# First attention of a fused block: the padded values as stationary operand in four column groups, with the heads turned back by transposes

## The chip, the cores and the metric

One core of one Trainium2 chip. The metric is the device time of one launch in microseconds; times given as a median are of three runs, and the profile is of one further execution. TensorE is called PE, its weight loads PEld, VectorE DVE, ScalarE ACT, GpSimd POOL, SyncE SP.

## The reference, cut to what matters

32 sequences x[t] of 128 rows by 128 features, each with a context ctx[t] of the same shape, go through four parts, each with a residual:

```
x = x + xattn0(layernorm(x), ctx)   # 16 heads of 8 features, rope, softmax over 128 keys
x = x + ffn0(layernorm(x))          # product-key experts: 8 heads, top 16 of 32 x 32 pairs
x = x + xattn1(layernorm(x), ctx)   # 16 heads, keys at strides 1, 2, 4, 8
x = x + ffn1(layernorm(x))          # rows quantised to 8 bits, a 128x128 product
```

The change is in the last steps of xattn0, for each sequence and head h:

```
attn = softmax(Q[h] @ K[h].T / sqrt(8))   # 128 queries x 128 keys
out[:, 8h:8h+8] = attn @ V[h]             # V[h]: 128 keys x 8
xattn0 = out @ W_o.T
```

The kernel keeps the exponentials undivided. V has a ninth column of ones for each head, so the product with it gives the sum of the exponentials too, and one reciprocal and one multiplication divide.

## The kernel before, in words

The 32 sequences ("tiles") are the steps of a software pipeline. In step s every engine works on several tiles at once: the first attention (pieces ending in _a) of tile s-1, the experts (pieces ending in _b, `hidden`, `experts`, `weighted`, `expert_weights`, `feed_forward`, `top_...`, `pairs_...`) of tiles s-2 and s-3, the second attention (_c) of tiles s-3 and s-4, and the last part (_d) of tiles s-5 and s-6. There are 38 steps. Each engine has its own list of pieces, written out by hand with `at(s - k, piece, ...)`; an engine does them in that order, and each piece begins with waits on semaphores that other engines raise. No planner and no due times: the lists are the schedule. All activations stay on chip. SP's queue carries only the load of x (two tiles ahead, after x1 of four tiles before is done), the four loads of the context and the store of the result.

The end of the first attention before the change, in order:

- `weights(t, g)` (PE, L340): four transposes of the exponentials a_p of head group g (four heads) into a PSUM bank, when ACT's `exps` has made them. `take_weights` (ACT, L533 by the helper `copy`) copies the 128x512 result to a_pt in SBUF.
- `weigh(t, g)` (PE, L350): for each of the four heads the stationary operand is a_pt of the head (128 keys x 128 queries), the moving one the 9 columns of a_v (8 of the values, one of ones). Results of the 16 heads stand side by side, 9 columns each, queries on the partitions, in the bank PT. An f32 product appears in the trace as two passes, each with a weight load and a matmul, so a group is eight of each.
- `sums_a` (DVE, L881): the reciprocal of the 16 sums, read from PT; `heads_a` (DVE, L887): the 128 head features times these, from PT to a_o.
- `output_rows_a` (PE, L357) transposes a_o into PT, `take_output_a` (ACT) copies it to a_ot, `output_a` (PE, L362) multiplies by W_o into the bank B0, `add_x1` (DVE, L895) adds the residual.
- Behind it: `stats_b`, `mean_b`, `var_b` (DVE), the root on POOL (`roots_ab`, L734, for this tile and the next one's first norm), `shift_a`, `shift_b` (DVE), the normalised rows on ACT, and their transposes on PE (`rows_a`, L303; `rows_b`, L368). In the next step follow `similarities` (L373), `project_a` (L310) and `rotate_a` (DVE, L870).

Around these stand, on PE: `feed_forward` (L398, 16 passes, needs both halves of b_cg from DVE's `weighted`, L975), `hidden` (L379), `experts` (L388, transposes accumulated into the bank pair H; its first half for head 0 needs ACT's `gelu` 0), `output_rows_c` (L464), `output_c` (L468, L469), `rows_c` (L405, needs ACT's `normalise_c`, which needs DVE's `shift_c`), `queries_c` (L410), `scores_c` (L433) and `scores` (L326, stationary and moving operand on 32 partitions, two row groups). On DVE: `add_x2` (L981, needs `feed_forward`), `heads_c` (c_o), `expert_weights` (L968, one per expert head), `amax_d` (L1047) and `pairs_first` (L939, needs POOL's `candidates`). On POOL: `rotated_a` (L750), `pair_sums` (L757), `candidates` (L780). On ACT: two loads of the function table a step (L539), one for Exp and one for Gelu; the Gelu one stands after the last `take_weights` and before `gelu` 0.

Of the kernel before, what the change touches and what calls it, by code (L numbers as in the profile page):

```python
# [11 lines left out]
P = 128  # L12
HEADS = 16
DK = P // HEADS
VW = DK + 1
GROUP = 4
# [46 lines left out]
def build(nc, x, ctxt, wq0, wk0, wv0, wo0, norm_w, subq, keys, down, up,  # L63
# [3 lines left out]
    def at(t, piece, *which):  # L67

        if 0 <= t < TILES:
            piece(t, *which)  # L70
# [12 lines left out]
    with ExitStack() as stack:  # L83
        def sb(name, shape, dt=F32):
            return stack.enter_context(nc.sbuf_tensor(name, shape, dt))
# [38 lines left out]
        xct = sb("xct", [P, NXCT, 2 * P])  # L124
        a_v = sb("a_v", [P, 2, HEADS, VW])
        a_rope = sb("a_rope", [P, 2, 4 * P])
# [67 lines left out]
        rows_a_at, proj_a_at, values_a_at = M1[:, 0:2 * P], M0[:, :], M1[:, 0:P]  # L194
        weights_a_at, heads_a_at = (M1, M1, B0, M1), PT[:, 0:HEADS * VW]
        out_rows_a_at, out_a_at = PT[:, 0:P], B0[:, 0:P]
# [8 lines left out]
        a_stat a_aggr a_var ab_rstd a_shift a_xn_ready a_tr xct_ready a_proj a_vproj a_vready a_rope_ready  # L205
        a_qk_ready a_kbd_ready a_score a_max a_exp a_ptr a_ptcopy a_pv a_rec_ready a_o_ready a_otr a_ot_ready a_wo x1_ready
        b_stat b_aggr b_var b_shift b_xs_ready b_tr b_xst_ready b_simmm b_sim_ready
# [66 lines left out]
        def _(pe):  # L274
# [68 lines left out]
            def weigh(t, g):  # L343
                pe.wait_ge(S["a_ptcopy"], GROUPS * t + g + 1)
                if g == 0:
                    pe.wait_ge(S["a_vready"], t + 1)
                    freed(pe, ("c_kbd_ready", 1, 1, t - 2), ("c_xt_ready", 1, 1, t - 3), ("a_ot_ready", 1, 1, t - 1), ("a_o_ready", 1, 1, t - 1))
                for j in range(GROUP):
                    h = GROUP * g + j
                    last = pe.matmul(heads_a_at[:, h * VW:(h + 1) * VW], a_pt[:, g, j * P:(j + 1) * P], a_v[:, t % 2, h, :],  # L350
                                     start=True, stop=True)
                last.then_inc(S["a_pv"], 1)

            def output_rows_a(t):
# [126 lines left out]
            for s in range(STEPS):  # L481
# [32 lines left out]
                at(s - 2, hidden, 0)  # L514
                at(s - 1, output_rows_a)
                at(s - 4, output_rows_c)
                at(s - 1, output_a)
                at(s - 2, hidden, 1)
                at(s - 2, experts, 0, (0,))
                at(s - 3, rows_c)  # L520
                at(s - 4, output_c)
                at(s - 3, queries_c)
# [4 lines left out]
        def _(act):  # L527
# [4 lines left out]
            def copy(to, of):  # L532
                return act.activation(to, of, ACT.Copy)  # L533
# [41 lines left out]
            def take_weights(t, g):  # L575
                act.wait_ge(S["a_ptr"], GROUPS * t + g + 1)
                wait(act, S["a_pv"], GROUPS * (t - 1) + g + 1)
                copy(a_pt[:, g, :], weights_a_at[g][:, :]).then_inc(S["a_ptcopy"], 1)

            def take_output_a(t):  # L580
# [97 lines left out]
            for s in range(STEPS):  # L678
# [27 lines left out]
                at(s - 1, take_weights, 2)  # L706
                at(s - 1, take_weights, 3)
                at(s - 2, load_table, ACT.Gelu)
                at(s - 1, take_output_a)
                at(s - 4, take_output_c)  # L710
                at(s - 2, gelu, 0)

        @block.gpsimd
        def _(pool):
            pool.memset(neghalf[:, :], -0.5)
            pool.memset(neground[:, :], -ROUND)
            pool.memset(ones[:, :], 1.0)
            pool.memset(a_v[:, :, :, DK:VW], 1.0)
            pool.memset(c_va[:, :, :, DK:VW], 1.0)
            pool.memset(c_vb[:, :, :, :, :], 0.0)  # L720
            pool.memset(c_p[:, :, W1:2 * P], 0.0).then_inc(S["setup_pool"], 1)
            pool.wait_ge(S["setup_pool"], 1)
            for i, (p0, p1) in enumerate(((0, 64), (64, 96), (96, 128))):
                pool.memset(c_vb[p0:p1, :, :, i, DK:VW], 1.0).then_inc(S["setup_pool"], 1)
                pool.wait_ge(S["setup_pool"], i + 2)
# [82 lines left out]
        def _(dve):  # L808
# [70 lines left out]
            def sums_a(t):  # L879
                dve.wait_ge(S["a_pv"], GROUPS * t + GROUPS)  # L880
                dve.reciprocal(a_rec[:, :], heads_a_at.rearrange("p (h d) -> p h d", d=VW)[:, :, DK])\  # L881
                    .then_inc(S["a_rec_ready"], 1)

            def heads_a(t):
                dve.wait_ge(S["a_rec_ready"], t + 1)
                wait(dve, S["a_otr"], t - 1)
                dve.tensor_tensor(a_o[:, t % 2, :].rearrange("p (h d) -> p h d", d=DK),  # L887
                                  heads_a_at.rearrange("p (h d) -> p h d", d=VW)[:, :, 0:DK],
                                  a_rec[:, :].unsqueeze(2).to_broadcast([P, HEADS, DK]), ALU.mult)\
                    .then_inc(S["a_o_ready"], 1)  # L890
# [186 lines left out]
            for s in range(STEPS):  # L1077
# [41 lines left out]
                at(s, mean_a)  # L1119
                at(s - 1, sums_a)  # L1120
                at(s - 3, mean_c)
                at(s - 1, heads_a)
                at(s - 3, var_c)
                at(s - 2, expert_weights, 1)
                at(s - 5, amax_d)
                at(s - 1, add_x1)
# [45 lines left out]
```

## Time and profile before

| | us |
|---|---|
| median of 3 runs (1064.03 to 1065.96) | 1065.74 |
| the profiled execution | 1061.01 |
| its span in the trace | 1059.2 |
| busy in the span: PE, PEld | 969.0, 802.0 |
| busy in the span: DVE, ACT, POOL | 946.0, 713.9, 781.7 |
| mean granted clock of PE, share of full | 0.945 |

The span is the time from the first to the last instruction of the trace; the rest of the execution's time lies around it. Busy times are of one engine each and overlap. A matmul's busy time includes its way through the array, so successive ones overlap and their starts tell more than their lengths. On DVE and ACT, too, an instruction begins up to 0.1 us before the one ahead has ended. The granted clock tells at which of its two levels, 2.4 GHz (1.00) or 1.2 GHz (0.50), PE ran; a number between is a stretch with both.

### The profile page before, as it was taken

What the parts mean: (1) busy time and instruction counts of PE and PEld (TensorE: products, weight loads), DVE (VectorE), ACT (ScalarE), POOL (GpSimd) and SP (SyncE); (2) the same over time, 40 slices, a digit from 0 to 9 for tenths busy, and PEclk for the clock granted to TensorE, in tenths of its full rate; (3) what the DMA queues carried; (4) which work ended last, traced back from release to release, by engine and by line L of the source; (5) the groups of instructions that cost most, each with busy time, mean ns of one, the idle gap of its engine ahead of it and who ended that gap; (6) DMA issues with size and microseconds to landing.
All of it is one profiled execution on the core that took longest, in us unless ns stands there. A gap on an engine that the chain in (4) does not pass through costs nothing.

```text
span 1059.2 us, 24564 instructions
## 1 busy us (share of the span) xinstructions
PE 969.0 (91%) x7049; PEld 802.0 (76%) x7049; DVE 946.0 (89%) x4669; ACT 713.9 (67%) x2306; POOL 781.7 (74%) x655
## 2 busy tenths in 40 slices
PE   5768999999999999999999999999999999999885
PEld 4547787887778788887778777887778788887673
DVE  3257899999999999999999999999999999999983
ACT  0334777777777777778777677778777777778542
POOL 0045688888888788888888788888888888888841
PEclk9557999999999999999999999999999999999885
DMA  4000000000000000000000000000000000000000
GB/s 139 6 6 6 7 6 2 5 9 10 10 8 9 8 7 4 9 9 9 9 9 9 10 6 4 9 8 10 9 9 9 9 6 5 9 2 4 4 3 10
DMA packets 20405, 11.21 MB, mean 11 GB/s; under 512 B 3889, under 2 KB 20017, under 8 KB 20145
## 3 DMA queue, kind: packets, MB, share of 16 engines
q1 hardware_dynamic: 20272, 9.65, 3.3%
q8 instruction: 58, 0.95, 0.4%
q14 instruction: 75, 0.61, 0.2%
HBM read 7.54 MB, written 2.10 MB: 9 GB/s over the span
## 4 chain that ended last, share of the span: by engine, by line
DVE 43%; PE 31%; issue 12%; POOL 8%; ACT 4%; SPq 1%; DMA 1%; DVEq 0%; POOLq 0%; ACTq 0%
DVE b_w L968 12%; PE PT L350 8%; DVE b_rest L927 7%; PE M L398 5%; POOL ab_r L734 4%; DVE b_top L921 4%; DVE b_top L933 4%; PE SC L326 4%; PE M L340 4%; DVE a_nmax L875 3%; PE H L388 3%; ACT a_p L571 3%; POOL b_sum L757 2%; DVE c_nmax L1006 2%; PE B L340 2%
## 5 line engine op out<-in xcount | busy, mean ns | idle before, releaser
L757 POOL TENSOR_TENSOR b_sum<-b_sim 128x1024 f32<-128x1024 f32 x256 | 483.6, 1909 | 51.5 <-DVE b_w L968 51.5
L968 DVE SCALAR_TENSOR_TENSOR b_w<-b_sum,b_thr 128x1024 f32<-128x1024 f32 x256 | 336.9, 1319 | 5.3 <-PE H L388 2.2
L388 PE MATMUL H<-const,b_w 128*128 128x128 f32 x2048 | 283.6, 278 | 3.7 <-DVE b_w L968 3.3
L388 PEld LDWEIGHTS H<-const,b_w 128*128 128x128 f32 x2048 | 241.6, 146 | 5.4 <-DVE b_w L968 4.7
L571 ACT ACTIVATE a_p<-SC,a_nmax 128x128 f32<-128x128 f32 x512 | 143.1, 384 | 39.2 <-DVE a_nmax L875 39.1
L734 POOL TENSOR_TENSOR ab_r<-ab_var,neghalf 128x2 f32<-128x2 f32 (+1 forms) x33 | 53.1, 1608 | 111.9 <-DVE ab_var L909 85.3
L350 PEld LDWEIGHTS PT<-a_v,a_pt 128*128 128x128 f32 x1024 | 130.6, 200 | 2.5 <-ACT a_pt L533 0.5
L350 PE MATMUL PT<-a_v,a_pt 128*128 128x9 f32 x1024 | 131.8, 257 | 0.0
L780 POOL TENSOR_TENSOR b_cand<-b_top 128x64 f32<-128x64 f32 (+5 forms) x224 | 120.0, 569 | 3.9 <-DVE b_top L933 3.9
L655 ACT ACTIVATE c_p<-SC,c_nmax 128x128 f32<-128x128 f32 (+3 forms) x512 | 111.4, 361 | 1.9 <-DVE c_nmax L1006 1.9
L533 ACT ACTIVATE a_pt<-M 128x512 f32<-128x512 f32 x96 | 57.8, 603 | 53.2 <-PE M L340 53.2
L875 DVE TENSOR_REDUCE a_nmax<-SC 128x4 f32<-128x512 f32 x128 | 84.6, 682 | 9.1 <-PE SC L326 9.0
L326 PE MATMUL SC<-a_kbd,a_qkt 32*128 32x512 f32 x256 | 75.9, 671 | 17.5 <-ACT a_p L571 11.2
L744 POOL TENSOR_TENSOR d_r<-d_r,neghalf 128x1 f32<-128x1 f32 x32 | 44.7, 1397 | 52.1 <-DVE d_r L1038 52.1
L539 ACT ACT_TABLE_LOAD x64 | 82.1, 1283 | 1.1
L927 DVE MATCH_REPLACE8 b_rest<-b_top,b_sim 128x32 f32<-128x32 f32 x512 | 82.9, 183 | 0.0
L379 PE MATMUL H<-b_xst,down_t 128*128 128x128 f32 x512 | 72.7, 287 | 0.0
L340 PEld LDWEIGHTS M<-const,a_p 128*128 128x128 f32 x384 | 44.8, 152 | 35.5 <-issue 25.8
L398 PE MATMUL M<-up_sb,b_cg 128*128 128x128 f32 x512 | 65.9, 283 | 2.9 <-DVE b_cg L975 2.9
L340 PE MATMUL M<-const,a_p 128*128 128x128 f32 x384 | 65.0, 294 | 3.7 <-ACT a_p L571 3.7
L533 ACT ACTIVATE a_ot<-PT 128x128 f32<-128x128 f32 x32 | 8.9, 277 | 85.6 <-PE PT L357 85.6
L379 PEld LDWEIGHTS H<-b_xst,down_t 128*128 128x128 f32 x512 | 65.0, 199 | 0.0
(161 smaller groups left out, 1983.4 us busy)
## 6 DMA issues: line engine op xcount, KB each, us to landing
a_x<-in_x_dram SPq DMA_DIRECT2D x32, 64.0 KB, 2.0
out_dram<-d_out SPq DMA_DIRECT2D x32, 64.0 KB, 1.8
raw<-in_L_ffn_wq_dram SPq DMA_DIRECT2D x1, 1024.0 KB, 5.2
a_ctx<-in_ctx_dram SPq DMA_DIRECT2D x64, 8.0 KB, 1.6
a_ctx<-in_ctx_dram SPq DMA_DIRECT2D x32, 32.0 KB, 2.0
raw<-n_L_ffn_expert_down_dram SPq DMA_DIRECT2D x1, 512.0 KB, 6.8
up_sb<-in_L_ffn_expert_up_dram SPq DMA_DIRECT2D x1, 512.0 KB, 5.5
a_ctx<-in_ctx_dram SPq DMA_DIRECT2D x32, 16.0 KB, 1.7
```

Of the source, the lines that this page charges most:

```text
L326: pe.matmul(SC[:, (g % 2) * 512:(g % 2) * 512 + 512], a_qkt[32 * g:32 * g + 32, t % 2, 0:P], a_kbd[32 * g:32 * g + 32, t % 2, :, :], start ...
L340: last = pe.transpose(weights_a_at[g][:, j * P:(j + 1) * P], a_p[:, g, j * P:(j + 1) * P], ident)
L350: last = pe.matmul(heads_a_at[:, h * VW:(h + 1) * VW], a_pt[:, g, j * P:(j + 1) * P], a_v[:, t % 2, h, :], start=True, stop=True)
L379: last = pe.matmul(H[:, c * P:(c + 1) * P], down_t[:, c, :], b_xst[:, t % 2, :], start=True, stop=True)
L388: last = pe.matmul(H[:, c * P:(c + 1) * P], b_w[:, h % NW, c * P:(c + 1) * P], ident, start=(h == 0 and c % 4 == 0), stop=(h == EH - 1), i ...
L398: last = pe.matmul(ffn_at, b_cg[:, t % 2, c * P:(c + 1) * P], up_sb[:, c, :], start=(c == 0), stop=(c == EC - 1))
L571: last = act.activation(a_p[:, g, j * P:(j + 1) * P], SC[:, sc:sc + P], ACT.Exp, bias=a_nmax[:, t % 2, h:h + 1])
L757: pool.tensor_tensor(b_sum[:, h % NS, :].rearrange("p (i j) -> p i j", j=NKEY), b_sim[:, t % 2, 2 * h, :].unsqueeze(2).to_broadcast([P, NK ...
L780: last = pool.tensor_tensor(to, one, two, ALU.add)
L875: dve.tensor_reduce(a_nmax[:, t % 2, GROUP * g:GROUP * (g + 1)], SC[:, (g % 2) * 512:(g % 2) * 512 + 512].rearrange("p (h k) -> p h k", k= ...
L927: last = dve.match_replace(b_rest[:, i, :], b_top[:, i, 0:8], b_sim[:, t % 2, i, :], LOW)
L968: dve.scalar_tensor_tensor(b_w[:, h % NW, :], b_sum[:, h % NS, :], b_thr[:, t % 2, h:h + 1], b_sum[:, h % NS, :], ALU.is_ge, ALU.mult).the ...
```

## The change

Operands of `weigh` change places. The stationary operand is now a_v of the head, padded with zeros to 32 columns (8 values, one of ones, 23 zeros), and the moving one is a_pt of the head, 128 columns. Head j of a group writes partitions 32j to 32j+31 of PT, group g the columns 128g to 128g+127, so PT holds the heads with the queries along the columns and is full. A new piece on ACT, `take_heads_a`, copies PT (128x512) to a_ht in SBUF, and a new one on PE, `heads_back_a`, transposes its four 128x128 blocks back into PT. `sums_a` and `heads_a` read the same 16 x 9 numbers, now 32 columns apart.

The lists move too. PE: `heads_back_a` stands where `output_rows_a` stood; `output_rows_a`, `output_c` and `output_a` now follow `hidden` 1 and the first half of `experts` 0. ACT: `take_heads_a` goes before the Gelu table load, `take_output_a` behind `gelu` 0. DVE: `sums_a` and `heads_a` go behind `expert_weights` 1.

```diff
-        a_v = sb("a_v", [P, 2, HEADS, VW])
+        a_v = sb("a_v", [P, 2, HEADS, P // GROUP])
+        a_ht = sb("a_ht", [P, GROUPS * P])
...
-        weights_a_at, heads_a_at = (M1, M1, B0, M1), PT[:, 0:HEADS * VW]
+        weights_a_at, heads_a_at = (M1, M1, B0, M1), PT
...
-                    last = pe.matmul(heads_a_at[:, h * VW:(h + 1) * VW], a_pt[:, g, j * P:(j + 1) * P], a_v[:, t % 2, h, :],
-                                     start=True, stop=True)
+
+                    last = pe.matmul(heads_a_at[32 * j:32 * j + 32, g * P:(g + 1) * P], a_v[:, t % 2, h, :],
+                                     a_pt[:, g, j * P:(j + 1) * P], start=True, stop=True)
                 last.then_inc(S["a_pv"], 1)
+
+            def heads_back_a(t):
+                pe.wait_ge(S["a_ht_ready"], t + 1)
+                for g in range(GROUPS):
+                    last = pe.transpose(heads_a_at[:, g * P:(g + 1) * P], a_ht[:, g * P:(g + 1) * P], ident)
+                last.then_inc(S["a_back"], 1)
...
                 at(s - 2, hidden, 0)
-                at(s - 1, output_rows_a)
+                at(s - 1, heads_back_a)
                 at(s - 4, output_rows_c)
-                at(s - 1, output_a)
                 at(s - 2, hidden, 1)
                 at(s - 2, experts, 0, (0,))
+                at(s - 1, output_rows_a)
+                at(s - 4, output_c)
+                at(s - 1, output_a)
                 at(s - 3, rows_c)
-                at(s - 4, output_c)
                 at(s - 3, queries_c)
...
+            def take_heads_a(t):
+                act.wait_ge(S["a_pv"], GROUPS * t + GROUPS)
+                wait(act, S["a_back"], t)
+                copy(a_ht[:, :], heads_a_at[:, :]).then_inc(S["a_ht_ready"], 1)
...
                 at(s - 1, take_weights, 3)
+                at(s - 1, take_heads_a)
                 at(s - 2, load_table, ACT.Gelu)
-                at(s - 1, take_output_a)
                 at(s - 4, take_output_c)
                 at(s - 2, gelu, 0)
+                at(s - 1, take_output_a)
...
-            pool.memset(a_v[:, :, :, DK:VW], 1.0)
+            pool.memset(a_v[:, :, :, :], 0.0)
...
             pool.wait_ge(S["setup_pool"], 1)
+            pool.memset(a_v[:, :, :, DK:VW], 1.0)
...
-                dve.wait_ge(S["a_pv"], GROUPS * t + GROUPS)
-                dve.reciprocal(a_rec[:, :], heads_a_at.rearrange("p (h d) -> p h d", d=VW)[:, :, DK])\
+                dve.wait_ge(S["a_back"], t + 1)
+                dve.reciprocal(a_rec[:, :], heads_a_at[:, :].rearrange("p (h d) -> p h d", d=P // GROUP)[:, :, DK])\
...
                 at(s, mean_a)
-                at(s - 1, sums_a)
                 at(s - 3, mean_c)
-                at(s - 1, heads_a)
                 at(s - 3, var_c)
                 at(s - 2, expert_weights, 1)
+                at(s - 1, sums_a)
+                at(s - 1, heads_a)
                 at(s - 5, amax_d)
                 at(s - 1, add_x1)
```

## Rows read from the trace of the kernel before

**Rows 1.** The page: busy time by engine, and the chain by engine

```profile
PE 969.0 (91%) x7049; PEld 802.0 (76%) x7049; DVE 946.0 (89%) x4669; ACT 713.9 (67%) x2306; POOL 781.7 (74%) x655
...
DVE 43%; PE 31%; issue 12%; POOL 8%; ACT 4%; SPq 1%; DMA 1%; DVEq 0%; POOLq 0%; ACTq 0%
```

**Rows 2.** Windows, one step: length; busy (count) of PE, PEld, DVE, ACT, POOL; clock; DMA

```profile
503.32:533.01 29.69, 28.56 (x220) 23.74 (x219) 28.86 (x146) 22.16 (x72) 24.61 (x21) 1.00 0.03 8
```

**Rows 3.** Timeline of DVE, one step: start, length, what, [idle before <-releaser]

```profile
501.01 0.68 DVE L975 TENSOR_TENSOR b_cg<-H,b_g 128x512 f32<-128x512 f32 x1
...
503.00 0.28 DVE L1018 TENSOR_TENSOR c_o<-M,c_rec 128x128 f32<-128x128 f32 x1
503.32 0.29 DVE L981 TENSOR_TENSOR x<-M,x 128x128 f32<-128x128 f32 x1
...
504.72 1.43 DVE L968 SCALAR_TENSOR_TENSOR b_w<-b_sum,b_thr 128x1024 f32<-128x1024 f32 x1
...
506.27 0.28 DVE L895 TENSOR_TENSOR x<-B,a_x 128x128 f32<-128x128 f32 x1
...
514.75 0.69 DVE L870 TENSOR_TENSOR a_rope<-M,const 128x512 f32<-128x512 f32 x1
...
525.67 0.99 DVE L939 MAX8 b_ctop<-b_cand 128x8 f32<-128x50 f32 x8 [0.62 <-POOL b_cand L780]
```

**Rows 4.** Timeline of POOL, from `rotated_a` to `candidates` of that step

```profile
515.52 0.73 POOL L750 TENSOR_TENSOR a_qkt<-a_rope 128x256 f32<-128x256 f32 x1 [0.37 <-DVE a_rope L870]
516.21 5.65 POOL L757 TENSOR_TENSOR b_sum<-b_sim 128x1024 f32<-128x1024 f32 x3
521.82 3.81 POOL L780 TENSOR_TENSOR b_cand<-b_top 128x128 f32<-128x128 f32 x7
```

**Rows 5.** Timeline of PE, 501 to 512 us, matmuls only

```profile
501.28 2.00 PE L398 MATMUL M<-up_sb,b_cg 128*128 128x128 f32 x16
...
504.91 0.28 PE L357 MATMUL PT<-const,a_o 128*128 128x128 f32 x1
...
505.56 0.49 PE L362 MATMUL B<-wt,a_ot 128*128 128x128 f32 x2 [0.24 <-ACT a_ot L533]
...
507.64 0.33 PE L405 MATMUL PT<-const,c_xn 128*128 128x128 f32 x1 [0.26 <-ACT c_xn L536]
507.80 0.39 PE L468 MATMUL M<-wt,c_ot 128*128 128x128 f32 x2
...
508.53 0.49 PE L410 MATMUL M<-c_xt,wt 128*128 128x128 f32 x2
...
511.38 0.33 PE L303 MATMUL M<-const,a_xn 128*128 128x128 f32 x1 [0.20 <-ACT a_xn L536]
```

**Rows 6.** The chain that ended last, one group of `weigh`: start, length, what

```profile
500.48 0.89 PE PT L350 x8
```

**Rows 7.** Timeline of PE: `similarities` with the product behind it, and `scores`

```profile
512.80 1.02 PE L373 MATMUL M<-w_sim,b_xst 128*128 128x512 f32 x2
513.66 0.61 PE L310 MATMUL M<-xct,wt 128*128 128x128 f32 x4
...
518.13 1.13 PE L326 MATMUL SC<-a_kbd,a_qkt 32*128 32x512 f32 x4
```

**Rows 8.** Timeline of ACT, last `take_weights` to `take_output_a`

```profile
500.52 0.60 ACT L533 ACTIVATE a_pt<-M 128x512 f32<-128x512 f32 x1 [0.26 <-PE M L340]
501.13 1.28 ACT L539 ACT_TABLE_LOAD   x1
...
505.23 0.28 ACT L533 ACTIVATE a_ot<-PT 128x128 f32<-128x128 f32 x1 [2.60 <-PE PT L357]
```

**Rows 9.** Windows, 5 us in which the granted clock fell (columns as in rows 2)

```profile
600.00:605.00 5.00, 4.80 (x22) 3.75 (x23) 3.91 (x8) 3.79 (x16) 2.02 (x2) 0.66 0.07 16
```

**Rows 10.** Timeline of DVE, two `add_x1` in a row around that fall

```profile
595.34 0.28 DVE L895 TENSOR_TENSOR x<-B,a_x 128x128 f32<-128x128 f32 x1
...
626.50 0.28 DVE L895 TENSOR_TENSOR x<-B,a_x 128x128 f32<-128x128 f32 x1
```

More of the change, by code:

```diff
@@ L205, in build @@
         a_stat a_aggr a_var ab_rstd a_shift a_xn_ready a_tr xct_ready a_proj a_vproj a_vready a_rope_ready
-        a_qk_ready a_kbd_ready a_score a_max a_exp a_ptr a_ptcopy a_pv a_rec_ready a_o_ready a_otr a_ot_ready a_wo x1_ready
+        a_qk_ready a_kbd_ready a_score a_max a_exp a_ptr a_ptcopy a_pv a_ht_ready a_back a_rec_ready a_o_ready a_otr a_ot_ready a_wo x1_ready
         b_stat b_aggr b_var b_shift b_xs_ready b_tr b_xst_ready b_simmm b_sim_ready
@@ L887, in heads_a @@
                 dve.tensor_tensor(a_o[:, t % 2, :].rearrange("p (h d) -> p h d", d=DK),
-                                  heads_a_at.rearrange("p (h d) -> p h d", d=VW)[:, :, 0:DK],
+                                  heads_a_at[:, :].rearrange("p (h d) -> p h d", d=P // GROUP)[:, :, 0:DK],
                                   a_rec[:, :].unsqueeze(2).to_broadcast([P, HEADS, DK]), ALU.mult)\
```

## The prediction

> **What bounds the kernel now.** The page comes first: VectorE (DVE) and TensorE (PE) are each busy about nine tenths of the span, so neither has much room, and the chain that ended last is led by DVE [rows 1]. An average over the span can't say which of them paces a step, so I took one step out of the middle. In 29.69 us DVE is busy 28.86 us and PE 28.56 us [rows 2]. The DVE timeline of such a step has one idle place of size: 0.62 us ahead of the first pass over the candidates (L939), ended by GpSimd (POOL) [rows 3]. That closes a loop. `rotate_a` starts at 514.75, POOL then adds the rotated halves, makes three pair sums and the candidates without a pause until 525.63 [rows 4], and DVE goes on at 525.67 and runs nearly solid to the next `rotate_a`. Between the first pass over the candidates and `rotate_a`, then, a microsecond added to DVE's stream is a microsecond added to the step; nothing there absorbs it. The two edits to DVE's order, and `add_x1`, lie in exactly that part.
>
> PE matters where DVE waits for it. At 503.32 `add_x2` starts some 0.13 us later than behind `c_o` alone (503.00 + 0.28, less the usual 0.09 of overlap), because the feed-forward product ends at 503.28 [rows 3, 5]. Everything else of PE in this stretch is just in time.
>
> **The change part by part, in the time of this one step.**
>
> *The four products of a group.* A group (four heads) is eight pairs of weight load and matmul in the trace and takes 0.89 us of the chain, 0.11 us a pair [rows 6]. Only 9 columns move, so it is the 128-column weight load that sets this pace. After the change 128 columns move and 32 are loaded. The price of moving comes from the similarity product: two passes of 512 columns start at 512.80 and the next product at 513.66 [rows 7], so 0.43 us a pass, 0.107 us for 128 columns. If the four column groups run one after another, eight passes take 0.86 us, with loads and drain 1.1 to 1.3. If they run beside each other, two passes take 0.21 us. The nearest row is L326, which has row groups of 32: its two products, four passes of 512 columns, would take 1.7 us in series and take 1.13 [rows 7], so groups do run beside each other and some 0.2 to 0.3 us goes to load and drain. I take 0.45 us until the group is done and 0.55 until the next full-width product runs; the bounds are 0.25 and 1.3. The Trainium skill (TensorEngine Tiling (Array Packing), Performance Considerations) recommends just this swap with column tiling for a narrow moving operand, up to four times faster; by that a group would take 0.22 us and `add_x1`, below, would come 0.4 us earlier than in my sum, 12 us over 30 steps.
>
> Four groups save about 1.4 us of PE a step, and almost none of it reaches DVE. Groups 0 and 1 run ahead of `weights` 2 and 3, which start when ScalarE's (ACT's) exponentials are done, not when PE is free. The saving of group 2 counts: the feed-forward product starts 0.35 earlier (its second half needs DVE's result of 501.01 + 0.68, which is there) and ends at 502.93. `add_x2` gains 0.12 us, then DVE's own work is in the way.
>
> *The way back.* From here I follow the new chain.
> - Group 3 starts at 502.77 instead of 503.12 and is done at 503.25.
> - ACT's `take_heads_a` copies 128x512 from PSUM: 0.60 us by its sister copy of 500.52 [rows 8], to 503.90. Before, nothing waited here: DVE read the result itself.
> - Behind it on ACT's queue stands the Gelu table load, 1.28 + 0.20 us. It ran at 501.13 to 502.63 and was hidden in an idle stretch of 2.60 us [rows 8]; now its cover is gone and it runs 503.90 to 505.40. Then `take_output_c` and `gelu` 0 follow, which ends near 506.17, as before.
> - PE: `hidden` 0, four transposes (0.45, at the 0.11 us of a load) at 504.2 to 504.65, `output_rows_c`, `hidden` 1 to 505.65, then about 0.55 us idle, for `experts` 0 needs `gelu` 0. The transposes fill time that PE has, and a_back is set at 504.9.
> - DVE reaches `sums_a` at 505.6 (behind `expert_weights` 1), so the way back of the heads costs it no wait. a_o is done at 506.16.
> - PE does the half of `experts` 0 from 506.2 to 506.65, only then `output_rows_a` (0.28 [rows 5]). ACT copies (0.28 [rows 8]) to 507.28. Meanwhile `output_c` has PE: it was issued at 507.80 and the product behind it at 508.53, 0.73 us [rows 5], so `output_a` goes out near 507.5 and takes 0.49.
> - `add_x1` starts at 508.0. It started at 506.27, and DVE would be free for it at 506.2 to 506.3 again, as the same instructions stand ahead of it. What covered this round trip was `expert_weights` 1, 1.43 us [rows 3]; with it moved ahead of `heads_a`, only `amax_d` is left.
>
> So DVE stands some 1.7 us at `add_x1`; less the 0.12 of `add_x2`, **1.6 us a step**. Behind `add_x1` the order is unchanged; the b root, `c_xn` and the rest move with it. The other edits cost nothing that shows: one more memset in the setup, where PE is still loading; DVE's strided reads have as many elements. Neither queue of DMAs is touched: loads of x wait for x1_ready of four tiles before.
>
> *The clock.* PE then has nothing between `output_a` (issued by 507.7) and `rows_c`. This came 1.37 us after `add_x1` started (507.64 against 506.27), so now at 509.4: an idle gap of 1.5 us where there was 0.26 [rows 5], and the half microsecond ahead of `gelu` 0. In the trace of before the granted clock fell from the 2.4 GHz level to the 1.2 GHz one in the middle of the kernel twice (steps at 360 and 600 us), each time right behind this stretch, in which PE stands idle 0.26 and 0.20 us [rows 5] and runs the narrow products of `scores_c`; one of the two is shown, 0.66 of full speed over 5 us [rows 9]. That step took from 595.34 to 626.50 [rows 10], 31.16 us, 1.47 more than 29.69. With the stretch emptier by some 2 us I expect the fall in three steps of four, at 1.5 us each: **1.1 us a step**. Bounds: none, and every step.
>
> **Sum.** Steps with a first-attention part of full load: about 30. In the first one or two, PE is slow and paces, and the cheaper groups give back some 2 us. 30 x (1.6 + 1.1) - 2 = 79 us. The profiled execution took 1061.0 (span 1059.2); the median of the runs is 1065.7, 0.4% higher. I add to the median: 1145.
>
> **Rivals.**
> - *The clock holds.* Speaking for it: in 25 or so of the full steps it held, though PE had small gaps. Against: the gaps become several times longer in the very place where it fell. Time: 1065.7 + 30 x 1.6 - 2 = 1112; with groups at the lower bound 1102. The Trainium skill (TensorE: Matmul & The Clock Gate, Why this matters for your kernels) ties mid-kernel throughput drops to idle gaps longer than any I expect in this step; by that rule this rival is the outcome. The trace does not agree so far, as the clock fell behind gaps of 0.26 and 0.20 us.
> - *The column groups don't run beside each other.* The change then doesn't do what it says. A group takes some 1.1 us; groups 2 and 3 put `add_x2` and the copy later, `add_x1` by 1.3 us more. PE has fewer gaps, so falls are rarer. 1065.7 + 30 x (2.9 + 0.5) = about 1168. Against: L326.
> - *Not slower.* The place is `add_x1`: if `output_rows_a` goes out right behind `heads_a`, the round trip is 0.28 + 0.28 + 0.49 and three hand-overs of 0.04, 1.17 us, less `amax_d` 0.2, so 1.0. It is paid for only if the 0.62 us ahead of L939 goes and 0.3 more of small waits; then the step is 29.7 again and the time 1066, or 1062 if a little more goes. It decides on whether that 0.62 can go. Against: POOL's work behind `rotate_a` is solid, so it can't from here.
> - *All steps fall*: 1157, within my case.
>
> **Chances.** Forecast (wait and frequent falls) 0.55; clock holds 0.32; serial groups 0.09; not slower 0.04. The range of 1100 to 1165 takes in the first two with the bounds of the group and leaves out most of the last two. A difference of 0.2% is about what a measurement of this kernel can tell from none; faster 0.02, same 0.02, slower 0.96.
>
> **What the profile after should show.** DVE idle ahead of `add_x1` some 1.7 us a step, released by the product of `output_a`; if this is under 0.8, the forecast's main term fails. ACT's table load behind the 128x512 copy of the heads. Column-group matmuls whose group is done in 0.3 to 0.6 us, else over 1. PE idle 1.5 us ahead of `rows_c`, PE busy share lower by some 10 points. Granted clock: slices below full speed all along the row where before there are two short ones. The 0.62 us ahead of L939 unchanged. A step of 31.3 us means that the clock held; 32.8 that it always fell.

## The result, and the profile after

The changed kernel takes 1186.92 us (median of 4 runs, 1185.27 to 1188.16) against 1065.85 in the same comparison: 1.113 times as long, 95% interval 1.110 to 1.116. Forecast were 1145 and a range of 1100 to 1165. The direction was right, the size was not: 121 us more instead of 79.

The page of the changed kernel, busy time, granted clock in 40 slices, and the chain by engine (its first and third line answer to [rows 1]):

```profile
PE 1019.8 (86%) x7177; PEld 775.6 (65%) x7177; DVE 964.8 (81%) x4669; ACT 747.8 (63%) x2338; POOL 759.9 (64%) x656
...
PEclk7569888889988888899888889998888899888885
...
POOL 36%; issue 22%; PE 20%; ACT 11%; DVE 10%; SPq 1%; DMA 0%; POOLq 0%; DVEq 0%; ACTq 0%
```

DVE, which was the bound, now has a fifth of its time free, and the clock's row is full of eights. PE's share went from 91% to 86%, five points and not the ten that I expected: its busy time rose, with four more transposes a step and with matmuls that last longer at the low clock. The next row is one step, from one `add_x1` to the next (windows view, columns as in [rows 2]). The step took 29.69 us and takes 34.12; DVE is busy 29.5 of them:

```profile
595.88:630.00 34.12, 30.60 (x222) 23.36 (x222) 29.50 (x145) 23.29 (x73) 23.65 (x20) 0.90 0.03 7
```

DVE's timeline in that step shows where the 4.4 us are; it answers to [rows 3]:

```profile
595.88 0.29 DVE L911 TENSOR_TENSOR x<-B,a_x 128x128 f32<-128x128 f32 x1 [1.55 <-PE B L370]
...
601.36 1.35 DVE L1022 TENSOR_REDUCE c_nmax<-SC 128x4 f32<-128x512 f32 x4 [0.78 <-PE SC L441]
...
604.18 1.28 DVE L984 SCALAR_TENSOR_TENSOR b_w<-b_sum,b_thr 128x1024 f32<-128x1024 f32 x1 [0.21 <-PE H L396]
606.69 0.69 DVE L886 TENSOR_TENSOR a_rope<-M,const 128x512 f32<-128x512 f32 x1 [1.22 <-PE M L311]
...
617.60 1.00 DVE L955 MAX8 b_ctop<-b_cand 128x8 f32<-128x50 f32 x8 [0.63 <-POOL b_cand L796]
...
624.88 0.29 DVE L997 TENSOR_TENSOR x<-M,x 128x128 f32<-128x128 f32 x1
...
626.02 1.76 DVE L984 SCALAR_TENSOR_TENSOR b_w<-b_sum,b_thr 128x1024 f32<-128x1024 f32 x1
627.70 0.24 DVE L897 RECIPROCAL a_rec<-PT 128x16 f32<-128x16 f32 x1
627.98 0.29 DVE L903 TENSOR_TENSOR a_o<-PT,a_rec 128x128 f32<-128x128 f32 x1
```

Cut the step in four and compare with [rows 3]:

| from, to | before | after |
|---|---|---|
| `add_x1` to `rotate_a` | 506.27 to 514.75: 8.48 | 595.88 to 606.69: 10.81 |
| `rotate_a` to `pairs_first` | 514.75 to 525.67: 10.92 | 606.69 to 617.60: 10.91 |
| `pairs_first` to `add_x2` | 525.67 to 533.01: 7.34 | 617.60 to 624.88: 7.28 |
| `add_x2` to `add_x1` | 503.32 to 506.27: 2.95 | 624.88 to 630.00: 5.12 |

Two pieces grew, the other two did not, the 0.62 us ahead of `pairs_first` among them. The piece from `add_x2` to `add_x1` is the part of the lists and of the way back: 2.17 us, less 0.06 won ahead of `add_x2`, 2.11. The piece behind `add_x1`, 2.33 us, has the same instructions in the same order on DVE, which now waits for PE three times, 0.78 + 0.21 + 1.22. PE's timeline says why (it answers to [rows 5] and [rows 7]):

```profile
594.05 0.63 PE L396 MATMUL H<-const,b_w 128*128 128x128 f32 x4 [0.45 <-ACT b_g L618]
594.51 0.27 PE L365 MATMUL PT<-const,a_o 128*128 128x128 f32 x1
594.62 0.39 PE L476 MATMUL M<-wt,c_ot 128*128 128x128 f32 x2
...
595.36 0.49 PE L370 MATMUL B<-wt,a_ot 128*128 128x128 f32 x2
597.26 0.33 PE L413 MATMUL PT<-const,c_xn 128*128 128x128 f32 x1 [1.41 <-ACT c_xn L545]
...
598.90 2.42 PE L441 MATMUL SC<-c_kbd,c_qt 32*128 32x240 f32 x8
...
603.86 1.89 PE L381 MATMUL M<-w_sim,b_xst 128*128 128x512 f32 x2
...
618.35 0.43 PE L352 MATMUL PT<-a_pt,a_v 128*32 128x128 f32 x8
618.71 0.66 PE L396 MATMUL H<-const,b_w 128*128 128x128 f32 x4
```

Behind `output_a` PE stands idle 1.41 us, then `scores_c` and the similarity product take much longer: 1.89 us for two passes of 512 columns against 1.02 [rows 7], and 2.42 us against this row of the kernel before:

```profile
509.48 1.44 PE L433 MATMUL SC<-c_kbd,c_qt 32*128 32x240 f32 x8
```

The last two rows of the changed kernel show that a group of the new product is through in 0.43 us. The windows of 1 us around it (columns as in [rows 2], granted clock third from the end) have the clock at the 1.2 GHz level from 598.8 to 605.6:

```profile
598.00:599.00 1.00, 0.98 (x8) 0.74 (x8) 1.00 (x4) 0.50 (x2) 0.53 (x1) 0.89 0.00 0
599.00:600.00 1.00, 1.00 (x4) 0.40 (x4) 0.96 (x3) 1.00 (x1) 1.00 (x1) 0.50 0.00 0
...
605.00:606.00 1.00, 1.00 (x5) 0.48 (x5) 0.46 (x1) 0.20 (x1) 0.00 (x0) 0.70 0.39 113
606.00:607.00 1.00, 1.00 (x11) 1.00 (x11) 0.31 (x1) 1.00 (x5) 0.00 (x0) 1.00 0.07 18
```

ACT's timeline has the order that the forecast followed, the copy of the heads, the table load, and only then `gelu` 0:

```profile
622.14 0.60 ACT L542 ACTIVATE a_pt<-M 128x512 f32<-128x512 f32 x1 [0.26 <-PE M L341]
...
625.26 0.60 ACT L542 ACTIVATE a_ht<-PT 128x512 f32<-128x512 f32 x1 [2.53 <-PE PT L352]
625.88 1.28 ACT L548 ACT_TABLE_LOAD   x1
...
627.44 0.59 ACT L618 ACTIVATE b_g<-H 128x512 f32<-128x512 f32 x1
```

PE's part of the same chain begins with the feed-forward product, which waits for ACT's copy of 622.14 + 0.60, as that copy frees its PSUM bank:

```profile
622.79 2.05 PE L406 MATMUL M<-up_sb,b_cg 128*128 128x128 f32 x16 [0.17 <-ACT a_pt L542]
624.77 0.43 PE L352 MATMUL PT<-a_pt,a_v 128*32 128x128 f32 x8
...
628.17 0.63 PE L396 MATMUL H<-const,b_w 128*128 128x128 f32 x4 [0.45 <-ACT b_g L618]
628.64 0.27 PE L365 MATMUL PT<-const,a_o 128*128 128x128 f32 x1
```

### The profile page after: what moved, and what is told of

The parts are those of the page before. It is cut to its first block, busy times and chain, and to the rows that moved or that the text cites. A ratio compares the mean times of both kernels' runs of the same rounds, so it can differ in the third digit from the quotient of the medians.

```text
span 1185.8 us, 24884 instructions
## 1 busy us (share of the span) xinstructions
PE 1019.8 (86%) x7177; PEld 775.6 (65%) x7177; DVE 964.8 (81%) x4669; ACT 747.8 (63%) x2338; POOL 759.9 (64%) x656
## 4 chain that ended last, share of the span: by engine, by line
POOL 36%; issue 22%; PE 20%; ACT 11%; DVE 10%; SPq 1%; DMA 0%; POOLq 0%; DVEq 0%; ACTq 0%
POOL b_sum L773 19%; POOL b_cand L796 10%; PE M L406 5%; POOL ab_r L750 4%; PE H L396 3%; ACT L548 3%; ACT a_p L580 2%; DVE b_ctop L955 2%; PE M L341 2%; PE B L341 2%; ACT a_pt L542 2%; DVE a_nmax L891 2%; ACT a_ht L542 2%; POOL d_r L760 2%; ACT b_g L618 1%
## 5 line engine op out<-in xcount | busy, mean ns | idle before, releaser
L984 DVE SCALAR_TENSOR_TENSOR b_w<-b_sum,b_thr 128x1024 f32<-128x1024 f32 x256 | 346.9, 1355 | 10.1 <-PE H L396 6.6
L396 PE MATMUL H<-const,b_w 128*128 128x128 f32 x2048 | 308.3, 294 | 16.2 <-ACT b_g L618 13.5
L396 PEld LDWEIGHTS H<-const,b_w 128*128 128x128 f32 x2048 | 259.1, 154 | 29.3 <-DVE b_w L984 22.3
L766 POOL TENSOR_TENSOR a_qkt<-a_rope 128x256 f32<-128x256 f32 x32 | 23.3, 728 | 100.6 <-DVE a_rope L886 100.6
L441 PE MATMUL SC<-c_kbd,c_qt 32*128 32x240 f32 x256 | 75.4, 677 | 2.7 <-ACT c_qt L633 0.5
L406 PEld LDWEIGHTS M<-up_sb,b_cg 128*128 128x128 f32 x512 | 61.0, 195 | 14.3 <-ACT a_pt L542 10.1
L760 POOL TENSOR_TENSOR d_r<-d_r,neghalf 128x1 f32<-128x1 f32 x32 | 20.6, 643 | 74.0 <-DVE d_r L1054 74.0
L542 ACT ACTIVATE a_ht<-PT 128x512 f32<-128x512 f32 x32 | 19.1, 597 | 77.4 <-PE PT L352 77.4
```

Of the source, the lines that this page charges most:

```text
L396: last = pe.matmul(H[:, c * P:(c + 1) * P], b_w[:, h % NW, c * P:(c + 1) * P], ident, start=(h == 0 and c % 4 == 0), stop=(h == EH - 1), i ...
L406: last = pe.matmul(ffn_at, b_cg[:, t % 2, c * P:(c + 1) * P], up_sb[:, c, :], start=(c == 0), stop=(c == EC - 1))
L984: dve.scalar_tensor_tensor(b_w[:, h % NW, :], b_sum[:, h % NS, :], b_thr[:, t % 2, h:h + 1], b_sum[:, h % NS, :], ALU.is_ge, ALU.mult).the ...
```

## The experiments

"Clean step" below is the distance of two `add_x1` without a fall of the clock between them; a "fall" is a stretch at the 1.2 GHz level inside the full part of the pipeline. Each ratio is to the kernel before in the same comparison.

### Filling PE's idle time

One gap filled (`e1_fill`), on top of the changed kernel:

```diff
+            def fill(t):
+                for i in range(12):
+                    pe.transpose(PT[:, P:2 * P], ident, ident)
...
                 at(s - 1, output_a)
+                at(s - 1, fill)
```

> The changed kernel with twelve idle transposes (ident by ident into columns 128 to 255 of PT, used by nobody at that time) put on PE's list right behind output_a, where PE stood idle 1.41 us a step ahead of rows_c. Theory: that gap is why the granted clock falls in every step, and the low clock costs 2.33 us of the 4.44 a step (add_x1 to rotate_a took 8.48 us before and 10.81 after). With the gap filled the clock holds in most steps, the step is 31.8 us and the time about 1187 - 31 x 2.3 = 1115 us. Rival: the fall has another cause (the column groups, the half microsecond ahead of gelu 0, the narrow products of scores_c), the low stretch stays 6.8 us a step and the time stays at 1185 to 1190.

Measured: 1132.41 us, ratio 1.067 (1.059 to 1.074). Steps alternate between 31.80 and 33.06 us. So the clean step is as expected; the falls went from every step to every second one, and from 6.8 to 3.4 us each. The rival (another cause, 1185 to 1190 us) is out; the time is above the 1115 expected, as half of the falls remain.

All three gaps filled (`e6_three_fills`): as above with 13, and four transposes into B0 ahead of the first half of `experts` 0, three into M1 behind `rows_c`, each behind the waits that the bank's next user has.

> The changed kernel with idle transposes in three of PE's gaps: four ahead of the first half of experts 0 (gap 0.45 us), thirteen behind output_a (1.41), three behind rows_c (0.37). With one gap filled the low clock came in every second step and the steps without it took 31.80 us. Theory: the clock follows how much PE stands idle in this stretch as a whole; with all three gaps filled it holds in nearly all steps, the step is 31.8 and the time about 1187 - 31 x 2.33 = 1113, perhaps a few us less for the fill of the pipeline. That would put 2.1 us a step on the lists and 2.3 on the clock. Rival: what makes the clock fall is the narrow products of scores_c or the column groups, whatever fills the gaps: 1130 as with one filled gap.

Measured: 1116.60 us against 1062.72, ratio 1.052 (1.047 to 1.057). Two falls in all; every other full step takes 31.80 us. Who DVE waited for, 100 to 1000 us (waits view: sum, times, longest):

```profile
DVE x L928 <- PE B L370: 43.3, 28, 1.7
DVE b_ctop L972 <- POOL b_cand L813: 18.3, 29, 0.6
DVE a_rope L903 <- PE M L311: 2.0, 2, 1.0
```

The wait at `add_x1` is untouched (1.55 us a step), the waits behind it are gone, and nothing else of the kernel was changed. That splits the loss: of 121 us, 67 went with the falls (29 steps at 2.33 us are 68) and 54 stay with the rest of the change, its lists and the way back. Against `e1_fill` the two small gaps are filled and one more transpose stands in the large one; so what idle time is left beside the large gap still brings a fall in every second step.

Only the two small gaps filled (`e12_small_gaps`): `e6_three_fills` without the 13.

> The changed kernel with PE's two small gaps filled (four idle transposes ahead of the first half of experts 0, three behind rows_c) and the large one of 1.41 us ahead of rows_c left. With the large one alone filled the low clock came in every second step for 3.4 us; with all three it came twice in all. Theory: the large gap by itself is enough for a fall in every step, the filled small ones only shorten it: 33.0 to 34.1 us a step, 1150 to 1187. Rival: it is the sum of the gaps that counts, and with 0.8 of 2.2 us filled the falls come in half the steps or fewer: 1115 to 1140.

Measured: 1180.07 us, ratio 1.112 (1.108 to 1.116); steps of 33.9 to 34.2 us but for two. PE's large gap was still there, as in the changed kernel (36.6 us in 26 times in the same window there too; waits of PE, 100 to 1000 us):

```profile
PE PT L423 <- ACT c_xn L557: 36.6, 26, 1.4
```

The large gap by itself brings the fall in nearly every step. The rival, that the sum of the gaps counts and 1115 to 1140 us follow, is out.

The kernel before with its 0.26 us gap filled (`e8_before_fill`): two such transposes behind the first half of `experts` 0.

> The kernel before with two idle transposes behind the first half of experts 0, where PE stands idle 0.26 us ahead of rows_c. In its trace the low clock came three times after the start of the pipeline, at 1.5 us each. Theory: these falls too come from idle time of PE in this stretch, and a filled gap of 0.26 us removes them: 3 to 4 us less, 1059 to 1062, and runs that differ less from each other. Rival: the falls don't come from that gap: 1063 to 1066, no difference.

Measured: 1060.59 us, ratio 0.999 (0.996 to 1.001). Its profile has three steps that a fall made 1.5 us longer, and a longer fall as the pipeline fills; that of the kernel before has two such steps (31.26 and 31.16 us) and a shorter fall there. No difference: the rare falls of the kernel before do not hang on that gap, as the forecast had read them, and what they hang on stays open.

### Which part of the change costs

DVE's order alone (`e3_dve_order`), on the kernel before:

```diff
-                at(s - 1, sums_a)
                 at(s - 3, mean_c)
-                at(s - 1, heads_a)
                 at(s - 3, var_c)
                 at(s - 2, expert_weights, 1)
+                at(s - 1, sums_a)
+                at(s - 1, heads_a)
```

> The kernel before with one thing of the change alone: sums_a and heads_a behind expert_weights 1 on DVE's list. No column groups, no copy, no transposes. Theory: the order alone makes most of the loss. PE stands at output_rows_a until a_o is there, 1.8 us later than before, and DVE stands at add_x1 for the round trip of 1.2 to 1.3 us; the step is 31.2 if the clock holds and up to 33.5 if it falls in every step: 1112 to 1185 us, nearer the upper end, as PE's gap is as long as in the changed kernel. Rival: the new product form and the way back make the loss, the order alone costs under 0.3 us a step: 1066 to 1075.

Measured: 1153.04 us, ratio 1.083 (1.074 to 1.093). The clean step is 31.42 us, `add_x2` to `add_x1` 4.66 instead of 2.95, and there are many falls. Who waited, DVE and then PE, 100 to 1000 us:

```profile
DVE x L895 <- PE B L362: 33.6, 27, 1.6
```

```profile
PE PT L357 <- DVE a_o L887: 45.9, 27, 1.7
```

Two moved instructions without any new work lose nearly 90 us (1063.4 in the same comparison), within what I expected. The order takes 1.7 us a step, some 50 us. The rest came with low stretches of 3.4 to 10.2 us in more than half of the steps. PE's gap of 1.7 us at `output_rows_a` is the new idle time ahead of them, but no run filled it, so that it sets them off is argued and not shown.

The new product alone (`e4_form_alone`), on the kernel before: padded values stationary, a_pt moving, four column groups; PT read in the wrong layout.

> The kernel before with the new product alone: padded values as stationary operand in four column groups, all lists as before, no copy and no transposes. Left out: the way back, so heads_a multiplies numbers of the wrong layout, and the ones fill the padding too. Theory: a group goes from 0.89 to about 0.46 us of PE, four groups save 1.7 us a step, and next to nothing of it reaches the end, as DVE's own stream and POOL's behind rotate_a pace the step: 29.5 to 29.7 us, 1060 to 1068, ratio 0.995 to 1.0; if PE's new idle time makes the clock fall more often, up to 1100. Rival: PE is the bound and the saving shows: 28.5 us a step, about 1030.

Measured: 1049.73 us, ratio 0.990 (0.984 to 0.996). The full step is 29.69 us as before, to the hundredth. What it wins it wins where PE paces, as the pipeline fills: the first `add_x1` comes at 51.68 us instead of 55.54, the last at 975.09 instead of 982.87. That is also about the difference of the two profiled executions (1053.48 and 1061.01). The medians are 13.7 us apart and this one is below the 1060 to 1068 that I expected; what the other 6 us come from stays open. The product form is not the culprit, and PE is not the bound of the full step. The feed-forward product starts hardly earlier here either, and now waits for ACT (waits of PE, 100 to 1000 us):

```profile
PE M L398 <- ACT a_pt L533: 5.6, 30, 0.3
```

The table load alone put back (`e2_table_first`), on the changed kernel:

```diff
+                at(s - 2, load_table, ACT.Gelu)
                 at(s - 1, take_heads_a)
-                at(s - 2, load_table, ACT.Gelu)
```

> The changed kernel with the Gelu table load back in ACT's idle stretch, ahead of take_heads_a. Theory: the load behind the copy holds gelu 0 back, that holds experts 0 and so output_rows_a back by 0.35 us (a_o is there at 628.27, the transpose goes out at 628.64). add_x1 comes 0.3 to 0.4 us earlier, DVE's wait there falls from 1.55 to about 1.2, PE loses its 0.45 us gap; if the clock still falls in each step the step is 33.8 and the time 1175, if the falls become rarer as little as 1110. Rival: the table load's place is harmless, since add_x1 hangs on DVE's heads_a alone: 1187.

DVE's list alone put back (`e5_dve_back`), the reverse of the diff of `e3_dve_order` on the changed kernel:

> The changed kernel with DVE's list as before (sums_a, heads_a ahead of expert_weights 1), nothing else. Theory: DVE's order is not the cause by itself; on PE's list output_rows_a stands behind the first half of experts 0, which waits for gelu 0, and that for the table load behind the copy of the heads. DVE would take a short wait at sums_a (the transposes back end near 1.8 us behind add_x2), and then still stand at add_x1 until the same moment, 5.1 us behind add_x2: step 34.1, time 1180 to 1187. Rival: DVE's order is the cause, the round trip is covered again and the step falls to 30 to 31 us if the clock holds, time 1075 to 1110.

Both (`e10_table_and_dve`):

> The changed kernel with both the table load ahead of take_heads_a and DVE's list as before; PE's list stays. Alone the one brought add_x1 0.2 us nearer to add_x2 (4.93 against 5.13) and the other nothing (5.12). Theory: each masks the other, as output_rows_a needs both a_o (DVE's order) and its turn behind experts 0 (gelu 0, the table load). Together a_o is there at 2.6 us behind add_x2 and experts 0 can go at 2.7; output_rows_a goes out at about 3.2, output_a behind output_c at 4.0, add_x1 at 4.5. If the low clock stays in each step: 33.5 us a step, 1160 to 1170; if it comes in part of them, down to 1110. Rival: they only add up, 4.9: 1176.

Measured: 1176.43 us (1.108; 1.102 to 1.115), 1185.89 (1.117; 1.112 to 1.121) and 1165.40 (1.096; 1.092 to 1.100). From `add_x2` to `add_x1` it takes 4.93, 5.12 and 4.73 us against 5.13. DVE's order on its own changes nothing on this kernel, as its timelines show (of DVE, then of PE; `add_x2` is at 588.08):

```profile
590.25 0.29 DVE L903 TENSOR_TENSOR a_o<-PT,a_rec 128x128 f32<-128x128 f32 x1
```

```profile
591.38 0.63 PE L396 MATMUL H<-const,b_w 128*128 128x128 f32 x4 [0.45 <-ACT b_g L618]
591.84 0.27 PE L365 MATMUL PT<-const,a_o 128*128 128x128 f32 x1
```

There a_o is done 2.46 us behind `add_x2` instead of 3.39, and `output_rows_a` goes out at 3.76 all the same, when `gelu` 0 and the half of `experts` 0 are through. With the table load ahead instead, `experts` 0 goes at 2.90, and `output_rows_a` at 3.53, held only now by a_o. Both together bring 0.40, where the parts bring 0.20 and 0.01: they do mask each other, but `add_x1` comes at 4.73 and not at 4.5, as the half of `experts` 0 and all behind it came 0.2 us later than I had worked out.

### Lists written anew

`e7_relist`: both edits above, and on PE

```diff
-                at(s - 2, hidden, 0)
+                at(s - 2, hidden, 0, 0)
                 at(s - 1, heads_back_a)
+                at(s - 2, hidden, 0, 1)
                 at(s - 4, output_rows_c)
-                at(s - 2, hidden, 1)
-                at(s - 2, experts, 0, (0,))
+                at(s - 2, hidden, 1, 0)
                 at(s - 1, output_rows_a)
-                at(s - 4, output_c)
+                at(s - 2, hidden, 1, 1)
                 at(s - 1, output_a)
+                at(s - 2, experts, 0, (0,))
                 at(s - 3, rows_c)
+                at(s - 4, output_c)
```

> The changed kernel with its three lists written anew: table load ahead of take_heads_a on ACT; sums_a, heads_a ahead of expert_weights 1 on DVE; on PE half of hidden 0, heads_back_a, the other half, output_rows_c, half of hidden 1, output_rows_a, the other half, output_a, and only then experts 0, rows_c, output_c. Same product, copy and transposes. Theory: the product form and the way back are nearly free when the round trips are covered, since both fill PE time that DVE does not wait for; the step is 29.7 to 30.0 us, the clock falls in few steps, and with the 8 to 9 us that the cheaper product saves while the pipeline fills the time is 1050 to 1068. Rival: the copy of 128x512 and the four transposes cost what they last (0.6 and 0.5 us and their waits) on DVE's path wherever they stand: 30.8 us a step and 1095.

Measured: 1108.94 us, ratio 1.045 (1.041 to 1.049). That is above both what I expected (1050 to 1068) and the rival (1095). The clean step is 30.50 us, nearer to the rival's 30.8 than to 29.7 to 30.0, and the clock fell in about half of the steps, which took 31.5 to 33.2 us. The wait at `add_x1` is gone, and one at `sums_a` has come (timeline of DVE):

```profile
431.18 0.26 DVE L901 RECIPROCAL a_rec<-PT 128x16 f32<-128x16 f32 x1 [0.70 <-PE PT L359]
```

`e9_best` moves the last group further ahead:

```diff
-                at(s - 3, feed_forward)
+                at(s - 3, feed_forward, 0)
                 at(s - 1, weigh, 3)
+                at(s - 3, feed_forward, 1)
+                at(s - 1, heads_back_a)
                 at(s - 2, hidden, 0)
-                at(s - 1, heads_back_a)
                 at(s - 4, output_rows_c)
+                at(s - 1, output_rows_a)
                 at(s - 2, hidden, 1)
+                at(s - 1, output_a)
                 at(s - 2, experts, 0, (0,))
-                at(s - 1, output_rows_a)
                 at(s - 4, output_c)
-                at(s - 1, output_a)
+                at(s - 1, fill)
                 at(s - 3, rows_c)
```

> The changed kernel with lists that give each round trip a cover: on PE the last group of the product between the two halves of feed_forward, the transposes back right behind it, then hidden 0, output_rows_c, output_rows_a, hidden 1, output_a, the first half of experts 0, output_c, two idle transposes, rows_c; on ACT the table load ahead of take_heads_a and take_output_a ahead of gelu 0; on DVE sums_a and heads_a ahead of expert_weights 1. In the earlier new lists DVE still stood 0.70 us at sums_a and PE 0.98 us ahead of rows_c. Theory: with the last group 0.9 us earlier the wait at sums_a goes, add_x2 comes 0.2 us later, the step is 29.8 to 30.0 us, the clock falls in few steps, and with 8 us saved at the start the time is 1058 to 1072. Rival: the way back can't be hidden, 30.4 us a step or more, over 1085.

Measured: 1087.70 us, ratio 1.022 (1.019 to 1.026); clean step 30.38, a fall in every third step or so. That is the rival's case (30.4 us or more, over 1085), not the 1058 to 1072 that I expected. The way back now delays neither `sums_a` nor, much, `add_x1`, but the feed-forward product comes later than I had worked out, and DVE waits for it at `add_x2` (waits of DVE, 100 to 1000 us):

```profile
DVE x L1005 <- PE M L411: 15.5, 29, 0.7
```

That is 99 us better than the changed kernel with the same product, copy and transposes (and two idle ones), so the lists and the clock are most of its loss; the clean step is still 0.7 us longer than before. No version with the way back reached the kernel before.

### DVE and POOL

`e11_pool_order`, on the changed kernel:

```diff
-                at(s - 2, pair_sums, 4)
                 at(s - 3, root_c)
+                at(s - 2, pair_sums, 4)
```

> The changed kernel with POOL's pair_sums 4 behind root_c instead of ahead of it, so that no pair sum runs while DVE does expert_weights 1. That instruction took 1.43 us before and 1.76 in the changed kernel, started 0.35 and 0.67 us ahead of the pair sum's end, and ended 1.08 us behind it in both. Theory: a pair sum on POOL holds DVE's large instruction up until it is through; without it expert_weights 1 takes 1.28 us and ends 0.4 to 0.5 us earlier, and a_o with it. The time hardly moves, since output_rows_a waits for experts 0 anyway: 1183 to 1190. Rival: the length comes from something else (operands, PSUM): 1.76 us as before.

Measured: 1187.26 us, ratio 1.117 (1.112 to 1.121). `expert_weights` 1 takes 1.29 us, as expected. Its start is late by an idle 0.28 us whose end no row explains, so it is through 2.79 us behind `add_x2` instead of 2.90, and a_o is only 0.12 us earlier, not 0.4 to 0.5. Timeline of POOL, then of DVE:

```profile
588.95 0.55 POOL L755 TENSOR_TENSOR c_r<-c_r,neghalf 128x1 f32<-128x1 f32 x1 [3.00 <-DVE c_r L1009]
589.47 2.74 POOL L773 TENSOR_TENSOR b_sum<-b_sim 128x1024 f32<-128x1024 f32 x1
```

```profile
589.15 1.29 DVE L984 SCALAR_TENSOR_TENSOR b_w<-b_sum,b_thr 128x1024 f32<-128x1024 f32 x1 [0.28 <-issue]
```

Now the pair sum is the slow one, 2.74 us instead of 1.9, and the root, which took 1.53 us beside this DVE instruction, takes 0.55. Whichever of the two large instructions starts first, the other's time is stretched by the overlap.

## Why the prediction was wrong, point by point

- **DVE's stream from `pairs_first` to `rotate_a` paces the step; PE's saving reaches nothing.** Held. `e4_form_alone` has the same 29.69 us, and POOL's part from `rotate_a` to `pairs_first` is 10.91 us as before.
- **A group of the new product: 0.45 us until it is done, 0.55 until the next product.** Held: 0.43 us. The next product starts 0.36 us behind its first matmul, and that matmul starts about 0.1 us late behind the group ahead, so a group costs PE 0.46. My bound of 1.3 and the rival of groups in series are out. By the Trainium skill (TensorEngine Tiling (Array Packing), Theoretical Speedup), which has up to four times for a dimension of up to 32, it could have been 0.22; the trace shows about twice, 0.89 to 0.43.
- **The way back: the table load loses its cover, `gelu` 0 and so `experts` 0 hold `output_rows_a`, and DVE stands at `add_x1`.** The mechanism held: 1.55 us a step against my 1.7, released by `output_a`. `e5_dve_back` shows that DVE's order does not set the moment here, and `e2_table_first` that the place of the table load does for 0.2 us.
- **"The saving of group 2 counts: the feed-forward product starts 0.35 earlier"**. This step failed. I had looked only at its input from DVE. Its PSUM bank is freed by ACT's copy of the last `take_weights`, done at 500.52 + 0.60 = 501.12 [rows 8], and the product already started at 501.28 [rows 5], so at most 0.16 us could be won. Counted from `pairs_first` (7.34 us ahead of `add_x2` before, so 495.98 on the forecast's scale), it started at 5.30 in the kernel before and at 5.19 in the changed one; the forecast has 4.95. Group 3 then starts at 7.17 and not at 6.79, 0.38 us late, and the whole chain keeps that: `output_rows_a` at 11.04 instead of 10.67, `add_x1` at 12.40 instead of 12.02. Of the 0.38, 0.24 are this wait and 0.14 the way from the start of the product to group 3 (1.98 us against 1.84), whose cause no run separates. `add_x2` gained 0.06 us, not 0.12.
- **"So DVE stands some 1.7 us at `add_x1`; less the 0.12 of `add_x2`, 1.6 us a step."** The 0.12 is subtracted twice: 508.0 already lies on the chain in which it was won, and 508.0 - 506.27 is 1.73. With the 0.38 that makes the 2.11 measured.
- **"DVE would be free for it at 506.2 to 506.3 again, as the same instructions stand ahead of it."** This too was wrong, but it cost nothing here. DVE is through with a_o 3.39 us behind `add_x2`; forecast were 2.96. The end of `expert_weights` 1 lies 2.83 us behind `add_x2` in the kernel before, with `sums_a` and `heads_a` ahead of it, and 2.90 in the changed one without them: ahead of it they were free, as without them it started earlier beside POOL's pair sum and just took 1.76 us instead of 1.43. Behind it they cost their 0.5 us in full. But a_o at 3.39 was still ready ahead of `output_rows_a` at 3.76, so this only turned waiting time of DVE into busy time, 1.55 us of wait instead of 1.7.
- **The clock: "the fall in three steps of four, at 1.5 us each: 1.1 us a step."** This term was off by a factor of two and is the greater part of the miss, some 37 us of it against 15 for the lists' term. That the gap ahead of `rows_c` sets off the falls is shown by `e1_fill`, `e6_three_fills` and `e12_small_gaps`. But the clock fell in every full step, and stayed low for 6.8 us, not about 3.4: it went low before `scores_c`, which I had not counted (2.42 us against 1.44 in the kernel before), and was low to the end of the similarity product. Measured: 2.33 us. I had taken the price of a fall from one step in which it came later and was half as long, and my bound for "every step" used the same price. That the falls of the kernel before came from its gap of 0.26 us was my ground for the term, and `e8_before_fill` does not bear it out.
- **Sum.** 30 x (1.6 + 1.1) - 2 was 79. With the measured terms, 29 steps of 4.44 are 129 us, less some 4 us of falls that the kernel before has too, so 124 or 125; from the first `add_x1` to the last the traces have 124.4 us more. With what lies ahead of and behind these, the profiled executions are 126.6 us apart; the medians are 121 apart, as the profiled execution of the kernel before was 4.8 us under its median. The 2 us to be won at the start were not: the first `add_x1` comes at 56.15 us instead of 55.54, and the two steps behind it take 62.03 instead of 62.13. `e4_form_alone` does win some 8 us there; what takes them back in the changed kernel no run shows.
- **Rivals.** The clock holds: `e6_three_fills` is that case made by hand, 1117 us where I had said 1112. That is as close as it is by luck in part: the lists' term alone was 15 us too low, while the kernel before was 3 us faster in that comparison and the run had won 4.6 us by the second `add_x1` (82.59 us instead of 87.17), where I had 2. The Trainium skill (TensorE: Matmul & The Clock Gate, Why this matters for your kernels) ties such drops to longer gaps; the trace does not agree, as a gap of 1.41 us brought one in every step. Not slower: it hung on the 0.62 us ahead of `pairs_first` going away, and that stayed 0.63.

## What to carry to other kernels

Moving an instruction past a long one that is itself held up by another engine is not neutral: ask what ended the long one, since what stood ahead of it may have been free. Ask of a product that is to start earlier not only when its inputs are there, but also when its PSUM bank comes free. When an edit opens a gap on TensorE, price the low clock by the work that follows the gap, at nearly twice its time (1.7 and 1.9 times here) and for every repetition, rather than by one mild fall found elsewhere in the trace. A cheaper instruction form on an engine that does not pace the step buys nothing there; what it needs in return (here a copy, four transposes, and a table load without cover) is paid on the path unless the lists cover it, and the best lists here covered all but 0.7 us a step.

## What the runs showed of the hardware that I had not expected

- Matmuls of four column groups, f32, 128 rows by 32 columns, do run beside each other: eight passes of 128 columns in 0.43 us, where eight in a row would take 0.86 at the 0.107 us a pass of the forecast's rows.
- The granted clock can lock to the step: 1.41 us of idle PE in a 34.1 us step gave a low stretch of 6.8 us in each of some 29 steps; twelve idle transposes in the gap made it 3.4 us in every second step.
- A 128x1024 instruction of DVE on SBUF operands and a 128x1024 one of POOL do not run at full speed together, in either direction: 1.28 to 1.76 us on DVE, 1.91 to 2.74 on POOL; and POOL's root on one column took 0.55 or 1.53 us by what DVE did beside it. The Trainium skill (SBUF — State Buffer, SBUF: two separate sides) says that the two engines share a port pair, and that of a DVE instruction with two SBUF inputs and a POOL one that reads SBUF, as here, the one that comes second is blocked until the first is through. The trace agrees in the main: the DVE instruction ends 1.08 us behind the pair sum in both kernels, though it started 0.35 us ahead of that end in one and 0.67 in the other. That is 0.20 less than the 1.28 it takes alone, so it had got through 0.2 us of its work by then.
